# Fourier layers: forward transform in 64-column halves, softshrink in three parts

### What does this kernel compute?

```python
def _L3_conv_ref(x, w1, b1, w2, b2):          # 8 blocks of 24 channels, LAMBDA = 0.01
    bias = x
    xs = jnp.fft.rfft2(x, axes=(1, 2))        # 16 x 9 = 144 modes, complex
    xs = xs.reshape(B, H, Wm, NUM_HEADS, BLOCK)
    xr, xi = jnp.real(xs), jnp.imag(xs)       # all modes are kept
    o1r = relu(einsum('bxyhi,hio->bxyho', xr, w1[0]) - einsum(..., xi, w1[1]) + b1[0])
    o1i = relu(einsum('bxyhi,hio->bxyho', xi, w1[0]) + einsum(..., xr, w1[1]) + b1[1])
    o2r = einsum('bxyho,hoi->bxyhi', o1r, w2[0]) - einsum(..., o1i, w2[1]) + b2[0]
    o2i = einsum('bxyho,hoi->bxyhi', o1i, w2[0]) + einsum(..., o1r, w2[1]) + b2[1]
    out_c = softshrink(o2r, LAMBDA) + 1j * softshrink(o2i, LAMBDA)
    return jnp.fft.irfft2(out_c.reshape(B, H, Wm, C), s=(H, W), axes=(1, 2)) + bias
```

### What was edited?

The forward transform multiplies one group at a time (64 columns) with one half of the table (144 columns); its real and imaginary results go to rows 0 to 63 and 64 to 127 of one bank, so that one copy of 128x144 per group fills `xf`. Token tiles are now the outer loop. The second mix is done group by group, both parts of a group in turn. Of the softshrink, the part of 48 modes is done on VectorE alone, the maximum of the other stays on ScalarE, and VectorE's step on it is done in two halves, real and imaginary. The inverse goes part by part over both token tiles.

```diff
--- before.py
+++ after.py
@@ -55,7 +55,9 @@
 FC = (96, FREQ - 96)
 SLOT = 64
 
-MIXED = ((2 * SLOT, 7, slice(0, 1)), (FC[0], 6, slice(1, 3)))
+FWD_BANK = (0, 1, 4, 5)
+MIX1_BANK = (2, 3, 6, 7)
+REST_BANK, FIRST_BANK = 1, 0
 LAMBDA = 0.01
 FWD = [1.0 / 16, 1.0]
 INV = [1.0 / 16, 1.0 / 256]
@@ -177,8 +179,8 @@
                    s_mm=18, max=18, mt_mm=UNITS, negT=UNITS, st_mm=15, exp=15, pv=UNITS, o_copy=3,
                    z_mm=3, inv_sum=3, o_tok=3, oT_mm=3, oT=3, proj=2, x1=2, x1b=1, x2_mm=2, x2_dve=1, x2_act=1,
                    up=MC, gelu=MC, down=2, out=2,
-                   fwd_done=2, xf_dve=2, xf_act=2, mix1_done=4, relu_act=2, relu_dve=2, mix2_done=2, over_ready=2,
-                   o2_ready=2, inv_done=2, f_out=2)
+                   fwd_done=4, xf_dve=2, xf_act=2, mix1_done=4, relu_act=2, relu_dve=2, first_done=1, rest_done=1,
+                   first_over=1, rest_over=1, first_ready=2, rest_ready=1, inv_done=2, f_out=2)
         S = {k: sem(k) for k in PER}
         preset = sem("preset")
         PRESETS = 12
@@ -535,21 +537,22 @@
 
 
             for f in range(2):
-                for gg in range(2):
-                    need(dve, "fwd_done", f, gg + 1)
-                    for z in range(2):
-                        last = v.tensor_scalar(xf[64 * z:64 * z + 64, 2 * gg, :], bank[gg][0:64, FREQ * z:FREQ * z + FREQ],
-                                               FWD[f], None, ALU.mult)
-                    last.then_inc(S["xf_dve"], 1)
+                for g in (0, 2):
+                    need(dve, "fwd_done", f, g + 1)
+                    v.tensor_scalar(xf[:, g, :], bank[FWD_BANK[g]][:, 0:FREQ], FWD[f], None, ALU.mult).then_inc(S["xf_dve"], 1)
                 for g in (1, 3):
                     need(dve, "mix1_done", f, g + 1)
-                    v.tensor_scalar(o1[:, g, 0:FREQ], bank[2 + g][:, 0:FREQ], w_mix[:, f, 896 + g:897 + g], 0.0, ALU.add, ALU.max)\
+                    v.tensor_scalar(o1[:, g, 0:FREQ], bank[MIX1_BANK[g]][:, 0:FREQ], w_mix[:, f, 896 + g:897 + g], 0.0, ALU.add, ALU.max)\
                         .then_inc(S["relu_dve"], 1)
-                for k, (rows, b, parts) in enumerate(MIXED):
-                    need(dve, "over_ready", f, k + 1)
-                    v.scalar_tensor_tensor(out=o2[0:rows, parts, :].rearrange("p k n -> p (k n)"), in0=bank[b][0:rows, 0:C * (k + 1)],
-                                           scalar=LAMBDA, in1=over[0:rows, parts, :].rearrange("p k n -> p (k n)"),
-                                           op0=ALU.add, op1=ALU.min).then_inc(S["o2_ready"], 1)
+                need(dve, "rest_done", f, 1)
+                v.tensor_scalar(over[:, 0, :], bank[REST_BANK][:, 0:C], LAMBDA, 0.0, ALU.subtract, ALU.max).then_inc(S["rest_over"], 1)
+                need(dve, "rest_over", f, 1)
+                v.scalar_tensor_tensor(out=o2[:, 0, :], in0=bank[REST_BANK][:, 0:C], scalar=LAMBDA, in1=over[:, 0, :],
+                                       op0=ALU.add, op1=ALU.min).then_inc(S["rest_ready"], 1)
+                need(dve, "first_over", f, 1)
+                for z in range(2):
+                    v.scalar_tensor_tensor(out=o2[0:FC[0], 1 + z, :], in0=bank[FIRST_BANK][0:FC[0], C * z:C * z + C],
+                                           scalar=LAMBDA, in1=over[0:FC[0], 1 + z, :], op0=ALU.add, op1=ALU.min).then_inc(S["first_ready"], 1)
                 for t in range(TILES):
                     need(dve, "inv_done", f, t + 1)
                     dst = xp[1][:, t, :, 0:48] if f == 0 else y_out[:, t, :].rearrange("p (g e) -> p g e", g=4)
@@ -675,20 +678,16 @@
                     gelu(l, f)
             act.wait_ge(ld_fourier, 48)
             for f in range(2):
-                for gg in range(2):
-                    need(act, "fwd_done", f, gg + 1)
-                    for z in range(2):
-                        last = s.activation(xf[64 * z:64 * z + 64, 2 * gg + 1, :], bank[gg][64:128, FREQ * z:FREQ * z + FREQ],
-                                            ACT.Copy, scale=FWD[f])
-                    last.then_inc(S["xf_act"], 1)
+                for g in (1, 3):
+                    need(act, "fwd_done", f, g + 1)
+                    s.activation(xf[:, g, :], bank[FWD_BANK[g]][:, 0:FREQ], ACT.Copy, scale=FWD[f]).then_inc(S["xf_act"], 1)
                 for g in (0, 2):
                     need(act, "mix1_done", f, g + 1)
-                    s.activation(o1[:, g, 0:FREQ], bank[2 + g][:, 0:FREQ], ACT.Relu, bias=w_mix[:, f, 896 + g:897 + g])\
+                    s.activation(o1[:, g, 0:FREQ], bank[MIX1_BANK[g]][:, 0:FREQ], ACT.Relu, bias=w_mix[:, f, 896 + g:897 + g])\
                         .then_inc(S["relu_act"], 1)
-                for k, (rows, b, parts) in enumerate(MIXED):
-                    need(act, "mix2_done", f, k + 1)
-                    s.activation(over[0:rows, parts, :].rearrange("p k n -> p (k n)"), bank[b][0:rows, 0:C * (k + 1)], ACT.Relu, bias=neg_lambda[0:rows, :])\
-                        .then_inc(S["over_ready"], 1)
+                need(act, "first_done", f, 1)
+                s.activation(over[0:FC[0], 1:3, :].rearrange("p k n -> p (k n)"), bank[FIRST_BANK][0:FC[0], 0:2 * C], ACT.Relu,
+                             bias=neg_lambda[0:FC[0], :]).then_inc(S["first_over"], 1)
 
         @block.tensor
         def _(pe):
@@ -917,37 +916,50 @@
 
             pe.wait_ge(ld_fourier, 48)
             pe.wait_ge(mix_signed, 4)
+            def first_modes(f, g):
+                w = w_mix[:, f, 512 + 96 * g:512 + 96 * g + 96].rearrange("p (z e) -> p z e", z=2)
+                return t_.matmul(bank[FIRST_BANK][0:FC[0], 0:2 * C].rearrange("p (z g e) -> p z g e", z=2, g=4)[:, :, g, :],
+                                 o1[:, g, 0:FC[0]], w, start=True, stop=True)
+
+            def other_modes(f, g):
+                w = w_mix[:, f, 512 + 96 * g:512 + 96 * g + 96].rearrange("p (z e) -> p z e", z=2)
+                for z in range(2):
+                    last = t_.matmul(bank[REST_BANK][SLOT * z:SLOT * z + SLOT, 48 * g:48 * g + 48], o1[:, g, FC[0]:FC[0] + SLOT], w[:, z, :],
+                                     start=True, stop=True)
+                return last
+
+            def back(rows, at, t):
+                return t_.matmul(bank[2 + t][:, 0:C], inv[0:rows, at, 128 * t:128 * t + 128], o2[0:rows, at, :],
+                                 start=(at == 0), stop=(at == 2))
+
             for f in range(2):
-                for gg in range(2):
-                    for t in range(TILES):
-                        need(pe, ("out", "f_out")[f], 1 - f, t + 1)
-                        last = t_.matmul(bank[gg][:, 0:2 * FREQ], xp[f][:, t, 2 * gg:2 * gg + 2, :].rearrange("p g e -> p (g e)"),
-                                         fwd[:, t, :], start=(t == 0), stop=(t == 1))
+                for t in range(TILES):
+                    need(pe, ("out", "f_out")[f], 1 - f, t + 1)
+                    for g in range(4):
+                        for z in range(2):
+                            last = t_.matmul(bank[FWD_BANK[g]][64 * z:64 * z + 64, 0:FREQ], xp[f][:, t, g, :],
+                                             fwd[:, t, FREQ * z:FREQ * z + FREQ], start=(t == 0), stop=(t == 1))
                         if t == 1:
                             last.then_inc(S["fwd_done"], 1)
                 for g in range(4):
                     need(pe, ("xf_dve", "xf_act")[g % 2], f, g // 2 + 1)
-                    t_.matmul(bank[2 + g][:, 0:FREQ], w_mix[:, f, 128 * g:128 * g + 128], xf[:, g, :], start=True, stop=True)\
+                    t_.matmul(bank[MIX1_BANK[g]][:, 0:FREQ], w_mix[:, f, 128 * g:128 * g + 128], xf[:, g, :], start=True, stop=True)\
                         .then_inc(S["mix1_done"], 1)
-                for k, (rows, b, _) in enumerate(MIXED):
-                    for g in range(4):
-                        need(pe, ("relu_act", "relu_dve")[g % 2], f, g // 2 + 1)
-                        w = w_mix[:, f, 512 + 96 * g:512 + 96 * g + 96].rearrange("p (z e) -> p z e", z=2)
-                        if k == 0:
-                            for z in range(2):
-                                last = t_.matmul(bank[b][SLOT * z:SLOT * z + SLOT, 48 * g:48 * g + 48], o1[:, g, FC[0]:FC[0] + SLOT], w[:, z, :],
-                                                 start=True, stop=True)
-                        else:
-                            last = t_.matmul(bank[b][0:rows, 0:2 * C].rearrange("p (z g e) -> p z g e", z=2, g=4)[:, :, g, :],
-                                             o1[:, g, 0:rows], w, start=True, stop=True)
-                    last.then_inc(S["mix2_done"], 1)
-                for k, (rows, _, parts) in enumerate(MIXED):
-                    need(pe, "o2_ready", f, k + 1)
+                for g in range(4):
+                    need(pe, ("relu_act", "relu_dve")[g % 2], f, g // 2 + 1)
+                    last = other_modes(f, g)
+                    if g == 3:
+                        last.then_inc(S["rest_done"], 1)
```

(13 more changed lines are left out.)

### Where does the old version spend its time?

One profiled execution on the slowest core, in us unless ns is written; L12 is line 12 of the kernel. 1 busy time (PEld: TensorE's weight loads), 2 busy tenths in 40 slices (PEclk: granted clock), 3 DMA queues, 4 the chain that ended last, 5 costly groups with the idle time before them and its releaser, 6 DMA issues.

```text
span 151.0 us, 2788 instructions; the slowest of 8 cores (147.7 to 151.0 us)
## 1 busy us (share of the span) xinstructions
PE 120.7 (80%) x1100; PEld 90.1 (60%) x1100; DVE 56.5 (37%) x168; ACT 52.8 (35%) x142; POOL 25.9 (17%) x52
## 2 busy tenths in 40 slices
PE   0689600298989978999999569989988899999991
PEld 0567400287867746448878358676766546877670
DVE  4326400148781116200536333976115500153531
ACT  3237500012535642335046501264744133052520
POOL 3647710001100003910108500000000400000000
PEclk9999995579968999999999955999999999999999
DMA  4889997454000599998005762000000000000001
GB/s 79 218 190 166 164 211 147 127 156 142 1 0 1 181 300 286 299 404 184 22 0 144 219 177 66 5 1 1 5 0 0 0 4 0 0 2 0 0 4 54
DMA packets 8611, 14.96 MB, mean 99 GB/s; under 512 B 1592, under 2 KB 6367, under 8 KB 8597
## 3 DMA queue, kind: packets, MB, share of 16 engines
q1 hardware_dynamic: 7333, 11.44, 26.9%
q0 software_dynamic: 1264, 3.33, 10.8%
HBM read 7.39 MB, written 0.20 MB: 50 GB/s over the span
## 4 chain that ended last, share of the span: by engine, by line
issue 37%; PE 30%; SPq 18%; DMA 4%; DVE 4%; POOL 3%; ACT 1%; POOLq 0%
PE bank L845 10%; SPq L256 7%; PE bank L853 5%; SPq L270 4%; SPq L251 4%; PE bank L924 3%; DMA b_rows<-in_b_rows 2%; DMA q_class<-in_q_class 2%; PE bank L948 2%; PE bank L713 2%; PE bank L703 2%; POOL rstd L348 1%; POOL x L354 1%; PE bank L861 1%; SPq L282 1%
## 5 line engine op out<-in xcount | busy, mean ns | idle before, releaser
L458 DVE TENSOR_REDUCE neg_max<-bank 98x2 f32<-98x392 f32 (+1 forms) x36 | 21.1, 604 | 21.6 <-PE bank L770 19.9
L861 PE MATMUL bank<-ident 128*128 128x256 bf16 x130 | 20.9, 299 | 5.0 <-DMA norms<-in_norms 5.0
L770 PE MATMUL bank<-k_aug,q_aug 123*98 123x196 f32 x48 | 11.2, 328 | 15.6 <-DMA q_aug<-st_r 11.6
L613 ACT ACTIVATE PT<-bank 98x392 f32<-98x392 f32 (+1 forms) x30 | 13.8, 512 | 15.7 <-PE bank L795 15.7
L770 PEld LDWEIGHTS bank<-k_aug,q_aug 123*98 123x98 f32 x48 | 7.7, 199 | 17.4 <-issue 15.1
L861 PEld LDWEIGHTS bank<-ident 128*128 128x128 bf16 x130 | 12.2, 106 | 7.6 <-issue 5.4
L845 PE MATMUL bank<-yT,w_up 128*128 128x256 f32 (+1 forms) x48 | 15.1, 428 | 0.1
L795 PE MATMUL bank<-q_aug,k_aug 124*98 124x196 f32 (+1 forms) x96 | 15.2, 282 | 0.0
L348 POOL TENSOR_TENSOR rstd<-veps,half_pow 128x2 f32<-128x2 f32 x4 | 2.9, 716 | 63.3 <-DVE veps L414 63.3
L795 PEld LDWEIGHTS bank<-q_aug,k_aug 124*98 124x98 f32 (+1 forms) x96 | 12.2, 185 | 2.1 <-ACT PT L613 1.6
L845 PEld LDWEIGHTS bank<-yT,w_up 128*128 128x128 f32 (+1 forms) x48 | 7.1, 186 | 7.9 <-issue 7.3
(11 more groups left out here) (88 smaller groups left out, 167.4 us busy)
## 6 DMA issues: line engine op xcount, KB each, us to landing
w_up<-in_w_up SPq DMA_DIRECT2D x2, 771.0 KB, 9.6
w_qkv<-in_w_qkv SPq DMA_DIRECT2D x2, 576.0 KB, 7.4
w_down<-in_w_down SPq DMA_DIRECT2D x2, 576.0 KB, 10.7
k_aug<-k_static_r POOLq DMA_DIRECT2D x1, 904.0 KB, 9.8
w_mix<-in_w_mix SPq DMA_DIRECT2D x1, 900.0 KB, 18.5
q_aug<-st_r SPq DMA_DIRECT2D x8, 112.0 KB
k_aug<-st POOLq DMA_DIRECT2D x8, 98.0 KB, 7.0
w_rel<-in_w_rel SPq DMA_DIRECT2D x2, 324.0 KB, 7.9
```

The source lines that it names most:

```text
L458: v.tensor_reduce(dst, src.rearrange("p (r m) -> p r m", r=2), AX.X, ALU.max, negate=True).then_inc(S["max"], 1)
L613: s.activation(PT[0:rows, p % PT_SLOTS, 0:m], bank[P2_BANK[p % 3]][0:rows, 0:m], ACT.Exp).then_inc(S["exp"], 1)
L770: last = t_.matmul(b[0:HALF, WIN * r:WIN * r + WIN], of(q_aug, j)[0:NEG, i, HALF * r:HALF * r + HALF], of(k_aug, j)[0:NEG, i, 0:WIN], star ...
L861: t_.matmul(bank[b][row:128, 0:2 * 128], ident_16[:, row:128], ident_16[:, :], start=True, stop=True)
```

### How fast was the old version?

| what | before |
|---|---|
| time, median of 3 runs | 153.02 us (152.78 to 153.18) |
| profiled execution: its own time | 152.79 us |
| profiled execution: span of the slowest core (5) | 151.0 us |
| spans of the 8 cores | 147.7 to 151.0 us |
| TensorE busy | 120.7 us (80%) |
| VectorE, ScalarE, GpSimd busy | 56.5, 52.8, 25.9 us |
| first Fourier layer, forward to second output tile | 131.5 to 140.0 us |
| second Fourier layer | 139.4 to 148.1 us |
| granted TensorE clock in both layers | 1.00 (2.4 GHz) |

### Did it help?

Slower: a run takes 1.0% more time than it did.

The changed kernel took 154.51 us (median of 4 runs) beside 152.90 us for the kernel before in the same comparison: ratio 1.0105, 95% interval 1.0061 to 1.015. It is slower, where 1.5 us less had been forecast. Medians here are of all executions of a kernel, while ratios and their intervals leave out slow ones, in which cores showed a lower granted clock. The profiled execution took 154.21 us, with a span of 152.4 us on its slowest core (0).

The account below looks back on a forecast made before the run. The prediction took each Fourier layer as one serial chain of TensorE, eviction and TensorE again, whose shortened links show in the time. Twice 0.65 us and 0.25 us at the end made 1.5 us off 153.0: 151.5 us, between 150.8 and 152.5.

Parts of the forecast that it names:

- The 64-column halves of the forward transform overlap: Forward transform: 32 instructions of 144 columns, neighbours writing different column halves, overlap and stay at about 2.2 us.
- The rival that the prediction named: Forward transform: column halves do not overlap, 4.1 us for 2.2 us per layer, 155.3 us; chance of slower 0.08.
- One copy per group and a stream of single groups: Up to the second mix: one 0.37 us copy for two taking 0.61 us, and single groups; 0.25 and 0.3 us.
- 0.7 us per layer (0.65 us in its sum): Gain per layer up to the second mix, 0.7 us together; the final sum counts 0.65 us per layer, twice.
- the wait for the second token tile: Forward transform: with the first token tile's work put ahead, this short wait goes, 0.15 us.
- keeps its length, interleaved: Second mix: its work takes as long group by group as before; no gain or loss counted.
- VectorE's halved softshrink step wins 0.2 us: Softshrink of the large part: ScalarE's 0.58 us stays, VectorE's step is halved, 0.2 us won.
- the inverse of the 48-mode part gives it back: Inverse: TensorE is still busy with the first part's inverse, which gives back the softshrink's 0.2 us.
- 0.25 us more at the very end: End of the kernel: second output tile follows after one product, not two, 0.3 us; counted as 0.25 us.

### Why was the prediction wrong?

The main cause of the slowdown is the second mix done group by group, 64 output columns and 96 in turn. "Layer 1" is here the time from its first forward product to that of layer 2, "layer 2" from there to the end of the last addition, and the tail from there to the end of the span; they took 7.93, 8.65 and 2.59 us before. With that one thing added to the old kernel each layer grew by 0.73 us and the time became 1.0132 (1.0071 to 1.0194) of before; with it taken out of the changed kernel the time was 0.997 (0.9936 to 1.0004) and layer 1 went from 8.58 to 7.73 us; and with the alternation kept but all its products 64 columns wide, layer 1 took 7.65 us. Of the 0.85 us between 8.58 and 7.73 us, 0.55 us go with the changes of width and 0.30 us with the order, by which the 48-mode part comes last.

Point by point:

- *The 64-column halves of the forward transform overlap, so it stays at about 2.2 us.* Right: 32 instructions in 2.18 us. The rival that the prediction named, halves one after another and 155.3 us, didn't happen; the time ended on that side for another reason.
- *One copy per group and a stream of single groups give 0.7 us per layer (0.65 us in its sum).* The mechanism was right, the size wrong: with the forward part alone changed, the layers shrank by 0.19 and 0.44 us. Of the 0.7 us, 0.55 us were for the copies and the stream of single groups, counted in full; from the first forward product of layer 1 to the second mix TensorE's chain took 3.36 us (2.18 + 1.18) for 3.64 us before, 0.28 us less. The four groups' mix products stand in one queue with the forward products, and in that kernel's chain TensorE works without a gap from the first forward product through the mixes (2.18, 1.18, 0.78 and 0.86 us). Once the copies are off the path, TensorE's own work is what remains. The other 0.15 us, for the wait for the second token tile, went as forecast in layer 2 (forward products of 2.18 us for 2.34 us), but layer 1 had none: 2.18 us before and after. And from the start of the inverse's last 8 instructions in layer 1 to the next forward product it took 1.49 us for 1.40 us. There the output width now changes too, from 128 to 64 columns; that this costs the 0.09 us wasn't tested by itself.
- *The second mix "keeps its length, interleaved".* This is the step that failed. Counted to the release of the 48-mode part it took 2.05 us for the 1.50 us of the same products in two blocks with that part last too: 0.55 us more per layer. A group took 0.59 us; all in one width, and with more instructions, 0.28 us. The Trainium skill says on its page "TensorEngine Tiling (Array Packing)", under Key Properties, that a change of tiling mode drains TensorE; the traces agree that time is lost at each change of width, though they show the time and not the drain itself. Its size is an estimate from them. With no change between them, 12 more instructions of 64 columns cost 0.35 us (16 took 0.63 us and 4 took 0.28 us, to the release), 0.03 us each, and 6 more of 96 columns 0.51 us (8 took 0.92 us and 2 took 0.41 us), 0.09 us each. So 4 and 2 of them need 0.12 and 0.17 us, and TensorE took 0.25 and 0.34 us from one kind to the other: some 0.13 and 0.17 us are lost, 0.3 us per group, which is also what 0.59 less 0.28 us says. The two blocks save five such changes, about 0.75 us, and win only 0.55 us. They reach the last groups sooner, whose products in the first block began 0.05 and 0.07 us after their ReLU ended; that this took back the other 0.2 us is likely, but wasn't tested.
- *VectorE's halved softshrink step wins 0.2 us, and the inverse of the 48-mode part gives it back: nothing gained, nothing lost.* It lost. Group by group that part is complete only at the end of the mix, and the chain then runs through its two steps on VectorE and all of the inverse. In two blocks, with that part last instead of first, layer 1 took 8.03 us and not 7.73 us: 0.30 us. Without that order the forecast holds: the new softshrink and the new order of the inverse, together, brought nothing to layer 1, 7.73 us with them and 7.74 us without, both with the new forward transform and the mix in blocks. Layer 2 was 8.01 us for 8.21 us, and the tail took that back, 2.91 us for 2.62 us.
- *0.25 us more at the very end.* Not there. The two output tiles now come closer together, but the two stores are issued one behind the other from the moment the first is ready, and took 1.16 to 1.17 us (1.15 us before). The time from the last addition to the end of the span grew from 2.59 to 2.93 us, which gives the gain of the second tile back.
- *The granted clock wasn't in the sum.* In four of eight cores of the changed kernel it fell from 1.00 to its lower level, 0.50 (1.2 for 2.4 GHz), within layer 2, and the inverse took 3.90 us for 2.22 us: a layer of 10.53 us for 8.84 us. On core 0 it fell at about 145.5 us; TensorE had been busy for 1.69 us of the 2.00 us from 143.0 to 145.0 us, and that busy time includes the stalls of the second mix, which show as busy. It fell inside the layers in the two kernels with both widths in turn (5 of 16 cores), and in none of 40 cores of the kernel before and of four variants without that, in one profiled execution of each. A longer wait is not what sets them apart: TensorE waits 0.52 and 0.58 us ahead of the inverse in the two where the clock fell, and 0.85 and 0.67 us with the 48-mode part last in blocks and with all products 64 columns wide, where it fell in no core. The Trainium skill's page "TensorE: Matmul & The Clock Gate", Part 1, ties the clock to recent activity and says that the monitor's window runs freely and doesn't start with the kernel; that only some cores of one program fell agrees with it. That the stalls bring the fall about is inferred from this pattern, as no run changed the clock alone.

The sum, then: 0.65 us in layer 1, 0.19 us in layer 2 and 0.34 us in the tail make 1.18 us that every core pays. The measured difference is 1.6 us (154.51 less 152.90). The other 0.4 us or so fit the clock's 1.69 us, which the slowest core paid in the profiled execution. But this share wasn't measured by itself, and the interval of the ratio, 0.9 to 2.3 us, holds 1.18 us too.

### What carries over to other kernels?

Keep TensorE products of one output width together: interleaving two widths cost 0.55 us in each layer here and had no part ready sooner, while cutting the wider product to the neighbour's width made the same interleaving cheap. When a copy is taken off a chain, look at what stands next in TensorE's own queue before counting its time as gained. And when groups are interleaved, ask which part is complete last, since everything that hangs on it moves onto the path.

### What did the runs show that was not expected?

- A change of output width costs TensorE time, by estimate some 0.15 us each between 64 and 96 columns. It shows nowhere as a wait: the profile counts TensorE as busy throughout, and only the start times give it away.
- A 96-column product cut into two of 64 columns costs next to nothing: the four instructions advanced TensorE by 0.18 us, and the two they replace need about 0.17 us (an estimate, 0.09 us each with no change of width between), or 0.34 us with the change behind them.
- The granted clock can fall in a stretch in which TensorE's longest wait is 0.52 us, in some cores only, and costs 1.69 us in a layer; why it falls stays open.
- Two stores of 96 KB issued in a row took 1.13 to 1.17 us on the queue in all seven kernels, whether their data became ready 0.65 us apart, as before, or 0.32 us, as after.
